# One key chunk of the attention context as three float16 products

**Profile.** One profiled execution on the slowest core, in us unless ns is written; L12 is line 12 of the kernel. 1 busy time (PEld: TensorE's weight loads), 2 busy tenths in 40 slices (PEclk: granted clock), 3 DMA queues, 4 the chain that ended last, 5 costly groups with the idle time before them and its releaser, 6 DMA issues.

```text
span 342.1 us, 7276 instructions
## 1 busy us (share of the span) xinstructions
PE 332.7 (97%) x2122; PEld 139.0 (41%) x2122; DVE 264.3 (77%) x454; ACT 254.2 (74%) x495; POOL 153.7 (45%) x159
## 2 busy tenths in 40 slices
PE   6989999999999999999999999999999999999995
PEld 2424333333443434443434444434443434343553
DVE  7899958647676888787988798878888896846563
ACT  1268796668787979788787878787878787777772
POOL 4201321173645465647373737383647465613210
PEclk9999999999999999999999999999999999999998
DMA  5400230044343535454545453544454545544303
GB/s 178 146 27 3 45 81 0 2 92 136 89 117 95 122 89 145 103 131 115 131 92 154 92 153 90 145 101 130 90 152 94 152 92 144 124 131 137 86 0 92
DMA packets 76682, 35.02 MB, mean 102 GB/s; under 512 B 65686, under 2 KB 74456, under 8 KB 76536
## 3 DMA queue, kind: packets, MB, share of 16 engines
q1 hardware_dynamic: 74916, 32.13, 37.9%
q0 software_dynamic: 192, 2.25, 1.8%
q10 hardware_dynamic: 1556, 0.43, 0.5%
HBM read 2.74 MB, written 4.46 MB: 21 GB/s over the span
## 4 chain that ended last, share of the span: by engine, by line
PE 88%; DVE 8%; ACT 1%; issue 1%; DMA 0%; SPq 0%; DVEq 0%; ACTq 0%
PE ps_o L649 34%; PE ps_s L599 26%; PE ps_a L677 3%; PE ps_c L712 3%; PE ps_c L657 3%; PE ps_a L695 2%; PE ps_b L698 2%; PE ps_a L698 2%; PE ps_b L695 2%; PE ps_a L696 2%; PE ps_b L696 2%; PE ps_o L634 1%; PE ps_a L634 1%; DVE table L1104 1%; PE ps_s L787 1%
## 5 line engine op out<-in xcount | busy, mean ns | idle before, releaser
L907 ACT ACTIVATE probs<-ps_s 128x1024 f32<-128x1024 f32 x128 | 130.6, 1036 | 10.7 <-PE ps_s L599 8.3
L649 PE MATMUL ps_o<-probs,xn 128*64 128x512 f32 x512 | 118.0, 599 | 0.0
L599 PE MATMUL ps_s<-lo_hi,hi_lo 64*128 64x512 f16 x256 | 76.7, 378 | 0.0
L599 PE MATMUL ps_s<-hi_lo,lo_hi 64*128 64x512 f16 x256 | 75.8, 378 | 0.0
L505 POOL TENSOR_TENSOR lnstat<-lnstat,minus_half 128x8 f32<-128x8 f32 x31 | 60.9, 1964 | 2.4
L649 PEld LDWEIGHTS ps_o<-probs,xn 128*64 128x64 f32 x512 | 33.5, 136 | 66.7 <-issue 60.7
L1214 DVE SCALAR_TENSOR_TENSOR h_lo<-h_hi,h 128x512 f16<-128x512 f16 x56 | 46.1, 822 | 5.8
L511 POOL TENSOR_TENSOR hl<-xn,hl 128x512 f16<-128x512 f32 x16 | 18.6, 1160 | 68.2 <-DVE hl L1190 68.2
L599 PE MATMUL ps_s<-hi_lo 64*128 64x512 f16 x128 | 48.1, 376 | 0.0
L599 PE MATMUL ps_s<-lo_hi 64*128 64x512 f16 x128 | 48.1, 376 | 0.0
L1209 DVE TENSOR_SCALAR h_hi<-h 128x512 f16<-128x512 f32 x56 | 31.1, 555 | 16.4 <-ACT h L930 16.4
(11 more groups left out here) (207 smaller groups left out, 592.9 us busy)
## 6 DMA issues: line engine op xcount, KB each, us to landing
wsel<-table SPq DMA_DIRECT2D x56, 193.0 KB, 2.2
lo_hi<-hi_lo SPq DMA_DIRECT2D x32, 128.0 KB, 2.3
out_h<-y_out SPq DMA_DIRECT2D x15, 256.0 KB, 2.6
stage<-in_experts POOLq DMA_DIRECT2D x1, 2064.0 KB, 8.0
wide<-stage SPq DMA_DIRECT2D x8, 129.0 KB, 2.1
hi_lo<-hl SPq DMA_TRANSPOSE x16, 3.1
out_h<-y_out SPq DMA_DIRECT2D x4, 64.0 KB, 1.9
yn_t<-hl SPq DMA_TRANSPOSE x15, 3.1
```

Source lines behind the costliest of these rows:

```text
L599: m = pe.matmul(ps_s[:, c % 2, f * HALF:(f + 1) * HALF], keys[f][:, c * P:(c + 1) * P], queries[f][:, f * HALF:(f + 1) * HALF], start=(n = ...
L649: m = pe.matmul(ps_o[f * D:(f + 1) * D, :], xn[:, q, c * D:(c + 1) * D], probs[:, c, f * HALF:(f + 1) * HALF], start=(c == 0), stop=(c == ...
L907: act.activation(probs[:, c, :], ps_s[:, c % 2, :], ACT.Exp, scale=float(D) ** -0.5, accum_out=denom[:, q, c:c + 1]).then_inc(s_exp, 1)
```

**Starting point.**

| | before |
|---|---|
| median of 3 runs | 344.2 us (344.19 to 344.42) |
| profiled execution | 344.23 us, span 342.1 us, mean granted clock 0.997 |
| PE busy | 332.7 us (97%), 2122 matmuls |
| DVE busy | 264.3 us (77%) |
| ACT busy | 254.2 us (74%) |
| POOL busy | 153.7 us (45%) |
| chain that ended last | PE 88%, DVE 8%; context products L649 34%, scores L599 26% |

**Computes.**

```python
h = tok_mlp(x)                                  # (16, 1024, 64)
n = layernorm(h)
scores  = einsum('bnd,bmd->bnm', n, n) / sqrt(64)
weights = softmax(scores, axis=-1)
context = einsum('bnm,bmd->bnd', weights, n)
h = h + context
# then: h = h + ffn(layernorm(h)), two layers with one routed and one shared
# expert for each group of 256 tokens, width 128, and an output projection
```

**Patch.** From batch 3 on, the context of key chunk 4 is made of three float16 products (x high by probs high, x low by probs high, x high by probs low) in place of the float32 product. ScalarE writes the high part of the chunk's `probs` right after the third pair of exponentials; VectorE writes the low part before it splits y. The late half is read in the order 5, 6, 7, 4, so that the exponentials of chunks 4 to 7 wait for the whole context of the batch before. `hl` gets two slots, one for each parity of the batch, since its parts are now read one turn longer.

```diff
@@ -58,6 +58,8 @@
 H_SCALE = 1024.0
 W_SCALE = 64.0
 C_SCALE = W_SCALE / H_SCALE
+SPLIT_CHUNK = 4
+FIRST_SPLIT = 3
 WI_SCALE = 64.0
 Y_SCALE = 1024.0
 
@@ -94,6 +96,7 @@
         h1_end = at("h1_end", [P, T], F32, 4 * T)
         h2_end = at("h2_end", [P, T], F32, 20 * T)
         h3_end = at("h3_end", [P, T], F32, 24 * T)
+        probs_part = at("probs_part", [P, 2, T], F16, 28 * T)
 
 
         table32 = sb("table", [P, E + 1, ENTRY])
@@ -164,7 +167,7 @@
         xn = sb("xn", [P, 2, NT * D])
         xsq = sb("xsq", [P, NT * D])
         y_t_end = xsq
-        hl = sb("hl", [P, NT, 2 * D], F16)
+        hl = sb("hl", [P, 2, NT, 2 * D], F16)
         hi_lo = sb("hi_lo", [P, 2, T], F16)
         lo_hi = sb("lo_hi", [P, 2, T], F16)
         lnstat = sb("lnstat", [P, 2, 3, NT])
@@ -234,6 +237,8 @@
         s_score = sem("s_score")
         s_exp = sem("s_exp")
         s_pv = sem("s_pv")
+        s_p_hi = sem("s_p_hi")
+        s_p_lo = sem("s_p_lo")
         s_ctx = sem("s_ctx")
         s_ctxt = sem("s_ctxt")
         s_rden = sem("s_rden")
@@ -350,6 +355,10 @@
 
             return ap[:, :].rearrange("p (j f t) -> p f j t", f=2, t=P)
 
+        def in_parts(i, c):
+
+            return c == SPLIT_CHUNK and not (isinstance(i, int) and i < FIRST_SPLIT)
+
         def over_d(ap):
 
             return ap.unsqueeze(2).to_broadcast([P, NT, D])
@@ -376,7 +385,7 @@
                 wait(sp, s_score, 8 * (b - 1))
                 sp.sem_inc(s_turned, 1)
                 sp.dma_start_transpose(hi_lo[:, q, :].rearrange("p (k t) -> p k t", t=P),
-                                       hl[:, :, :].rearrange("p k d -> p (k d)")).then_inc(s_hilo[q], 16)
+                                       hl[:, q, :, :].rearrange("p k d -> p (k d)")).then_inc(s_hilo[q], 16)
 
             def swap(b, q):
 
@@ -511,7 +520,7 @@
                 pool.tensor_tensor(x_lo, tiles(x_n), x_hi, ALU.subtract).then_inc(s["lo"], 1)
 
             def low_x(b, q):
-                low(n1, xn[:, q, :], hl[:, :, 0:D], hl[:, :, D:2 * D], b)
+                low(n1, xn[:, q, :], hl[:, q, :, 0:D], hl[:, q, :, D:2 * D], b)
 
             def low_y(b):
                 low(n2, yn[:, :], tiles(hl2[:, 0, :]), tiles(hl2[:, 1, :]), b)
@@ -638,17 +647,34 @@
             for u in range(STEPS + 1):
                 mlp_step(u)
 
+            LATE = (5, 6, 7, SPLIT_CHUNK)
+
             def context(i, q, chunks):
 
 
                 for c in chunks:
                     if c == 0:
                         wait(pe, s_ctx, i)
+                    last = c == (SPLIT_CHUNK if chunks == LATE else NT - 1)
+                    if in_parts(i, c):
+                        context_in_parts(i, q, c, last)
+                        continue
                     wait(pe, s_exp, 8 * i + c + 1)
                     for f in range(2):
                         m = pe.matmul(ps_o[f * D:(f + 1) * D, :], xn[:, q, c * D:(c + 1) * D],
-                                      probs[:, c, f * HALF:(f + 1) * HALF], start=(c == 0), stop=(c == NT - 1))
+                                      probs[:, c, f * HALF:(f + 1) * HALF], start=(c == 0), stop=last)
                     m.then_inc(s_pv, 1)
+
+            def context_in_parts(i, q, c, last):
+
+
+                wait(pe, s_p_lo, i - FIRST_SPLIT + 1)
+                for n, (x_part, p_part) in enumerate(((0, 0), (1, 0), (0, 1))):
+                    for f in range(2):
+                        m = pe.matmul(ps_o[f * D:(f + 1) * D, :], hl[:, q, c, x_part * D:(x_part + 1) * D],
+                                      probs_part[:, p_part, f * HALF:(f + 1) * HALF],
+                                      start=False, stop=(last and n == 2))
+                m.then_inc(s_pv, 1)
 
             def ctx_transposes(b):
                 wait(pe, s_ctx, b + 1)
@@ -719,7 +745,7 @@
                     m = pe.transpose(bank[:, j * P:(j + 1) * P], y_t[:, j * P:(j + 1) * P], ident[:, :])
                 m.then_inc(s_ytt, 1)
 
-            EARLY, LATE = range(NT // 2), range(NT // 2, NT)
+            EARLY = range(NT // 2)
 
             def filling_turn(i, q):
 
@@ -903,9 +929,14 @@
                     if c == 0:
                         wait(act, s_rden, i - 1)
                     wait(act, s_score, 8 * i + c + 1)
-                    wait(act, s_pv, 8 * (i - 1) + c + 1)
+                    wait(act, s_pv, 8 * (i - 1) + (c + 1 if c < NT // 2 else NT))
                     act.activation(probs[:, c, :], ps_s[:, c % 2, :], ACT.Exp, scale=float(D) ** -0.5,
                                    accum_out=denom[:, q, c:c + 1]).then_inc(s_exp, 1)
+
+            def probs_high(i):
+
+                wait(act, s_exp, 8 * i + SPLIT_CHUNK + 1)
+                act.activation(probs_part[:, 0, :], probs[:, SPLIT_CHUNK, :], ACT.Identity).then_inc(s_p_hi, 1)
 
             def inner_relus(b, parities=(0, 1)):
 
@@ -968,6 +999,8 @@
                     relus2(i - 3, 1 - q, (ps_a, ps_b))
                 if has(0):
                     exps(i, q, 2)
+                if has(0) and in_parts(i, SPLIT_CHUNK):
+                    probs_high(i)
                 if has(-3):
                     add_bo(i - 3, ps_c[:, :])
                 if has(0):
@@ -1185,9 +1218,9 @@
 
             def norm_x(b, q):
                 norm(0, n1, b, xn[:, q, :])
-                if not isinstance(b, int) or b >= 1:
-                    dve.wait_ge(s_hilo[1 - q], (b - 1 - (1 - q)) * 8 + 16)
-                dve.tensor_copy(hl[:, :, 0:D], tiles(xn[:, q, :])).then_inc(n1["hi"], 1)
+                wait(dve, s_hilo[q], (b - q) * 8)
+                wait(dve, s_pv, 8 * (b - 1))
+                dve.tensor_copy(hl[:, q, :, 0:D], tiles(xn[:, q, :])).then_inc(n1["hi"], 1)
 
             def norm_y(b):
                 wait(dve, n2["lo"], b)
@@ -1254,6 +1287,12 @@
                 dve.wait_ge(s_store[q], (b - q) * 8)
                 dve.tensor_tensor(by_half(y_out[:, q, :]), halves(bank), by_half(x_m), ALU.add)\
                    .then_inc(s_out, 1)
+
+            def probs_low(i):
+
+                wait(dve, s_p_hi, i - FIRST_SPLIT + 1)
+                dve.tensor_tensor(probs_part[:, 1, :], probs[:, SPLIT_CHUNK, :], probs_part[:, 0, :], ALU.subtract)\
+                   .then_inc(s_p_lo, 1)
 
             def ctx_out(b):
                 wait(dve, s_pv, 8 * (b + 1))
@@ -1304,6 +1343,8 @@
                     squares(0, n1, i + 2, xsq)
                 if has(-1):
                     norm_y(i - 1)
+                if has(0) and in_parts(i, SPLIT_CHUNK):
+                    probs_low(i)
                 if has(-3) and not (isinstance(i, int) and i == B1):
                     split_y(i - 3)
```

**Effect.** New time over old: 1.0019, so close to no change.

The kernel after takes 344.8 us (median of 20 runs, 343.88 to 345.76) against 344.19 us before (343.96 to 344.44). The ratio is 1.0019, 95% interval 1.0013 to 1.0025: slower by about 0.2%, where 342.0 us was forecast. The profiled execution has a span of 343.0 us at a mean granted clock of 0.998.

A forecast was written before the change was run, and what follows sets the result against it. TensorE was taken to bound the kernel: 0.20 us saved in each of 13 batches, 2.6 us in all, gives 341.6 us. With 0.4 us of loss kept for VectorE, the forecast was 342.0 us, between 341.0 and 344.9.

The forecast's parts named there:

- TensorE paces: Steady stretch of the loop: TensorE busy 53.00 of 53.00 us, so columns taken off it should shorten the loop.
- the chunk saves 0.20 us: Late context on TensorE: the new chunk costs about 0.70 us against 0.90, saving 2.6 us over 13 batches.
- ScalarE's high part takes about 1.0 us: ScalarE before the bias addition: a pass over 1024 columns, about 1.0 us, should fit into 1.33 us of idle time.
- VectorE's low part costs about 1.38 us: VectorE before the split of y: about 1.38 us against 0.29 and 1.04 us idle, 1.33 together, all but full.
- 0.4 us of loss: Allowance in the forecast total for VectorE's idle time being all but full: 0.4 us.
- The way to be slower: VectorE's low part stretched 0.54 us, gap overrun 0.59, TensorE waits 0.39 net over 12 turns: 348.9 us; chance of slower 0.25.
- The second slot only relaxes a wait: Buffer for the parts of x: a second slot only relaxes a wait; no time was put on it.

**Why the prediction was wrong.**

The main cause: the change took 0.21 us a turn off TensorE and put 0.9 us a turn on a loop that TensorE is not part of. VectorE's low part of probs begins 0.17 us ahead of GpSimd's low part of yn, which rises from 1.16 to 2.07 us. That pass lies on a closed chain: y's transpose, GpSimd's addition and reciprocal root, VectorE's yn, GpSimd's low part of yn, and SyncE's queue, in which four weight loads stand ahead of the next transpose of y. The chain came round in about 17.7 us (17.41 to 17.97) from the first turns with a split chunk on, while TensorE ran its turns in 17.38. After four turns the lead was used up. VectorE's centring then ended 0.5 to 1.1 us behind the start of the inner products, and ScalarE, which works in order, passed the delay to TensorE: the products of the second expert layer wait for ScalarE's relu, and the whole excess of the middle turns over 17.38 us lies in front of them. With only SyncE's order changed, so that the transpose of y does not stand behind the weight loads, the changed kernel took 341.14 us in place of 344.8; the same move took the kernel before from 344.19 to 343.77.

- *TensorE paces, and the chunk saves 0.20 us in each of 13 batches, 2.6 us.* Right in the saving: a turn that nothing else holds up fell from 17.59 to 17.38 us. That TensorE would still pace after the saving did not hold: with the costs kept and the float32 product put back, the kernel took 344.32 us, no more than with the cheaper product.
- *ScalarE's high part takes about 1.0 us and fits into its idle 1.33 us.* Right: 1.09 to 1.12 us, and the fastest kernel of all, at 341.14 us with SyncE's order moved, has it.
- *VectorE's low part costs about 1.38 us and just fills 1.33 us of idle time, for which 0.4 us of loss is enough.* This is the step that failed. The pass was cheaper than that, 1.22 us, and was not stretched in any turn. But only VectorE's own idle time was counted. What was left out is what the pass does to GpSimd beside it (2.07 us in place of 1.16), and that GpSimd's next results come back to VectorE a turn later by way of SyncE's queue. The loss came to over 3 us (344.8 less the 341.14 and 341.78 us of the two kernels that removed it).
- *The way to be slower: the low part itself is stretched, the centring is late, and ScalarE and TensorE wait, 348.9 us.* The last link was right, the first was not. The low part was expected to be stretched like the first step of the split of y, 1.23 us. But in the kernel before that step began under GpSimd's pass and ended 0.28 us after it (193.43 against 193.15), while the low part begins ahead of that pass, so that GpSimd waited in its place. The size was too large: turns rose to between 17.5 and 17.9, and only after four turns. A large single piece came at the end, where SyncE's four wide loads for the batch before last stand ahead of yn's transpose. They took from 296.73 to 302.16, 5.43 us in place of 4.80 before, with 1.40 us for issuing the first load, where the others took about 0.5; the reason stays open. The transpose came at 302.30, where it was 301.54 before; TensorE idles 1.55 us and that turn lasts 18.99 us, against 17.62 with SyncE's order moved.
- *The second slot only relaxes a wait.* Nothing in the runs speaks against it; it was not tried alone.

Taking the GpSimd stretch away by itself did not help. With the low part moved behind the split of y, GpSimd's pass took 1.16 to 1.43 us and the kernel still 344.72 us; without any low part it took 343.9 us. In both, GpSimd then adds the mean while VectorE makes its second cast of h2 or the pass behind it. The cast takes 1.27 us in place of 0.42, or the pass behind it 1.39 in place of 0.69, and the centring is late by that road. The kernel before has the same collision and bore most of it: a centring that ended up to 0.50 us behind the start of the inner products held nothing up, and one of 0.59 to 0.65 us, with the long cast, cost 0.1 to 0.2 us in its turn. That is the 0.4 us which moving SyncE's order gave there. With the low part behind the split and the mean added behind the centring, and SyncE's order as in the changed kernel, it took 341.78 us. So two separate edits each let the saving through, and what they share is the early centring. No run adds the mean later while GpSimd's pass stays stretched, so how much of the loss comes from the stretch alone is not shown. Held against the trace with only SyncE's order moved, the kernel after loses 2.1 us in its turns before the last and 1.4 us in the last; the two were not tried apart.

**What to carry to other kernels.**

When the engine that sets the pace is made faster, look for closed chains from turn to turn that do not pass through it, and compare their length with the new turn, not the old one: their slack here was about 0.8 us (an estimate: 17.59 less the 17.7 us that the chain took with 0.9 us added), and nothing pointed to it, since the profile page said 97% for TensorE. Before putting a pass on an engine with idle time, see which other engine works beside it at that moment and what waits for that engine; and keep short issues that others wait for ahead of long rows of issues in an in-order DMA queue. Where one collision is moved, check what moves into the place of it.

**What the runs showed of the hardware.**

VectorE and GpSimd hold each other up, and in the overlaps shown here the pass that began second paid. VectorE's subtraction of two SBUF tiles began 0.17 us ahead of GpSimd's 128x512 subtraction and kept its 1.22 us; GpSimd's took 2.07 us in place of 1.16. With the low part moved behind the split, VectorE's subtraction once began under a GpSimd pass (299.38 against 298.87) and took 2.07 us itself. In the same way VectorE's 128x512 cast of one tile from float32 to float16 took 1.27 us in place of 0.42 when it began under a GpSimd pass, and ended 0.28 us after that pass did (232.89 against 232.61 with the low part moved behind the split); the split step in the changed kernel did the same (194.33 against 194.05). A VectorE pass that reads a tile in PSUM, the product of the context with the reciprocal sums (128x512), was not held up: 0.69 us, begun at 200.70 under GpSimd's 1.16 us from 200.52. The Trainium skill, "GPSIMD Engine Reference", section "Key points", says that GpSimd shares its SBUF interfaces with VectorE, with contention from VectorE instructions in a 2-port perf mode or with two SBUF inputs. The trace agrees as to the two SBUF inputs, with 2.07 against 1.16 us.

Issuing four loads of the weights, each with its register load, kept SyncE's queue busy for 5.7 us (195.39 to 201.07), a third of a turn, on a queue that the table of busy times does not list.
